# Causal mask of two narrow attentions: from mask products on TensorE to clears on POOL and additions on DVE

**Profile.** One profiled execution on the slowest core, in us unless ns is written; L12 is line 12 of the kernel. 1 busy time (PEld: TensorE's weight loads), 2 busy tenths in 40 slices (PEclk: granted clock), 3 DMA queues, 4 the chain that ended last, 5 costly groups with the idle time before them and its releaser, 6 DMA issues. The chain is left out here.

```text
span 3703.1 us, 47288 instructions
## 1 busy us (share of the span) xinstructions
PE 3326.8 (90%) x18478; PEld 1154.1 (31%) x18478; DVE 2373.8 (64%) x2977; ACT 2089.5 (56%) x2743; POOL 1481.6 (40%) x1018
## 2 busy tenths in 40 slices
PE   6889989888999998788888786999999999999987
PEld 3223323432333234111111153333333333333324
DVE  3766672246566623799999845766666666666624
ACT  2456565234654653799999742545455555555544
POOL 3534510022212000000000002888888888888880
PEclk7779988778998988555555576999999999999998
DMA  2000000000000000221212001000000010000000
GB/s 94 24 24 24 13 1 1 0 1 1 1 1 1 1 1 34 20 19 13 19 13 19 1 1 29 15 15 15 15 15 15 17 27 15 15 15 15 15 1 12
DMA packets 52511, 53.64 MB, mean 14 GB/s; under 512 B 41473, under 2 KB 42625, under 8 KB 51778
## 3 DMA queue, kind: packets, MB, share of 16 engines
q1 hardware_dynamic: 49698, 41.18, 6.2%
q0 software_dynamic: 2592, 9.44, 0.8%
HBM read 25.44 MB, written 4.19 MB: 8 GB/s over the span
## 5 line engine op out<-in xcount | busy, mean ns | idle before, releaser
L1621 POOL TENSOR_TENSOR wi_acc<-wi_acc,wi_pr 128x1024 f32<-128x1024 f32 x448 | 1054.3, 2353 | 148.4 <-ACT wi_pr L1815 99.8
L829 DVE TENSOR_REDUCE na_pmax<-ps 128x2 f32<-128x1024 f32 (+3 forms) x640 | 671.6, 1063 | 443.5 <-PE ps L658 222.1
L1815 ACT ACTIVATE wi_pr<-ps,d_undo 128x1024 f32<-128x1024 f32 x512 | 562.3, 1113 | 591.1 <-PE ps L1651 554.3
L1870 DVE TENSOR_REDUCE wi_pmax<-ps 128x1 f32<-128x512 f32 x1024 | 658.8, 686 | 353.1 <-PE ps L1693 352.3
L787 ACT ACTIVATE na_pr<-ps,n_undo 128x1024 f32<-128x1024 f32 (+3 forms) x640 | 617.1, 986 | 394.0 <-PE ps L639 231.2
L1194 PE MATMUL ps<-di_qs,di_ks 72*128 72x512 bf16 x1024 | 528.6, 620 | 85.8 <-ACT ps L1222 28.2
L1205 DVE TENSOR_REDUCE di_m_head<-ps 128x1 f32<-128x1024 f32 x512 | 580.6, 1211 | 15.2 <-PE ps L1194 15.2
L1222 ACT ACTIVATE ps<-ps,di_m_head 128x1024 f32<-128x1024 f32 x512 | 557.1, 1091 | 21.6 <-DVE di_m_head L1205 21.5
L1665 PE MATMUL ps<-wi_pr,wi_v 128*64 128x512 f32 x2048 | 494.4, 603 | 1.2 <-ACT wi_pr L1815 1.2
L683 PE MATMUL ps<-na_pr,na_vs 128*32 128x256 f32 (+1 forms) x4608 | 379.2, 416 | 10.9 <-ACT na_us L779 10.2
L1648 PE MATMUL ps<-wi_qq,wi_kk 128*128 128x512 f16 x1024 | 309.9, 384 | 6.8 <-ACT wi_pr L1815 5.9
(11 more groups left out here) (324 smaller groups left out, 3531.5 us busy)
## 6 DMA issues: line engine op xcount, KB each, us to landing
wi_qq<-wi_high SPq DMA_DIRECT2D x32, 256.0 KB, 4.3
bf_tu<-f_up POOLq DMA_DIRECT2D x9, 512.0 KB, 4.6
bf_td<-f_down POOLq DMA_DIRECT2D x9, 512.0 KB, 5.1
di_qs<-dq_parts SPq DMA_DIRECT2D x144, 32.0 KB
di_ks<-dk_parts SPq DMA_DIRECT2D x144, 32.0 KB
wi_kh<-wi_high SPq DMA_DIRECT2D x16, 256.0 KB, 3.1
wi_kk<-wi_high SPq DMA_DIRECT2D x16, 256.0 KB, 4.8
wi_kk<-wi_low SPq DMA_DIRECT2D x16, 256.0 KB, 4.7
```

What stands on the lines that cost most here:

```text
L829: nc.vector.tensor_reduce(pmax[:, u % 2, 2 * p:2 * p + 2, tile - CH * c, kc], pair(("m", 2 * n + x))[:, :, 0:m], AX.X, ALU.max).then_inc(m ...
L1621: nc.gpsimd.tensor_tensor(part, so_far, pr[:, n % RING, :], ALU.add).then_inc(summed.sem, 2 if t == 1 else 1)
L1815: nc.scalar.activation(pr[:, n % RING, :], ps[:, slot(n):slot(n) + 2, :].rearrange("p a b -> p (a b)"), ACT.Exp, scale=w["d_undo"][:, inde ...
L1870: nc.vector.tensor_reduce(pmax[:, 2 * j + n:2 * j + n + 1], bank(e + n), AX.X, ALU.max).then_inc(took_v.sem, 1)
```

**Old kernel.**

| what | before |
|---|---|
| median of 3 runs | 3704.88 us |
| the profiled execution's own time | 3704.84 us |
| its span in the profile | 3703.1 us |
| busy: PE, DVE, ACT, POOL | 3326.8, 2373.8, 2089.5, 1481.6 us |
| 50 to 460 us (most of attention "a"): PE, DVE, ACT, POOL busy; granted clock | 365.12, 262.39, 225.03, 187.63 us of 410; 0.81 |
| 760 to 1400 us (attention "b"): the same | 582.69, 355.83, 339.23, 100.21 us of 640; 0.88 |

**Reference program.**

```python
def _L0_attn_a_ref(x, ...):                      # block 1, kind "a"
    qkv = x @ in_proj_w.T + in_proj_b            # q, k, v as (b, s, 16, 8)
    scores = jnp.einsum('bqhd,bkhd->bhqk', q, k) * d ** (-0.5)
    scores = jnp.where(_mask(s)[None, None], -jnp.inf, scores)   # masked where key > query
    attn = jax.nn.softmax(scores, axis=-1)
    ctx = jnp.einsum('bhqk,bkhd->bqhd', attn, v).reshape(b, s, e)
    return ctx @ out_proj_w.T + out_proj_b

def _L0_attn_b_ref(x, ...):                      # block 3, kind "b": the same, with
    ...
    scores = jnp.einsum('bhid,bhjd->bhij', Q, K) / scale
    delta = jnp.einsum('bhie,bhje->bhij', QJ, jnp.tanh(K))
    scores = scores + lambda_attn * delta
    scores = jnp.where(causal, -jnp.inf, scores)
    ...
```

**Patch.** The mask products are gone from both the score steps and the maxima steps. After the exponentials of a diagonal score step, POOL sets the entries with key later than query to zero (`clear_future`), and the first `apply` of that step waits for it. For a diagonal maxima step DVE adds a row of the mask while it takes the maximum, one instruction per head in place of one per pair of heads. Some buffers are shared or moved, and the two mask tables become one.

```diff
+                def clear_future(n):
+
+                    pool.wait_ge(exped.sem, exped.base + 2 * (n + 1))
+                    at = pr[:, n % PRING, :, :, 0:P].rearrange("p a b m -> p (a b) m")
+                    nc.gpsimd.affine_select(out=at, in_=at, compare_op=ALU.is_ge, fill=0.0, base=0,
+                                            pattern=[[0, LANES], [1, P]], channel_multiplier=-1).then_inc(cleared.sem, 1)
...
                     if not busy and s >= 8:
                         next(steps, None)
+                    for n in s_now:
+                        if masked_step(n):
+                            clear_future(n)
...
-                    masked = t >= CH * c
...
-                                                  start=(x == 0), stop=(not masked and x == len(operands) - 1),
+                                                  start=(x == 0), stop=(x == len(operands) - 1),
                                                   tile_position=(LANE * l, 0))
-                    if masked:
-                        for i in range(2):
-                            mm = nc.tensor.matmul(out[:, i, 0:P], w["identb"][:, :], w["mask_kq"][:, :], start=False,
-                                                  stop=True)
...
-                    if masked:
-                        for i in range(2):
-                            mm = nc.tensor.matmul(out[:, i, m - P:m], w["identb"][:, :], w["mask_qk"][:, :], start=False,
-                                                  stop=True)
...
                     if half == 0:
                         pe.wait_ge(exped.sem, exped.base + 2 * (n + 1))
+                        if masked_step(n):
+                            pe.wait_ge(cleared.sem, cleared.base + len([m for m in range(n + 1) if masked_step(m)]))
...
-                    nc.vector.tensor_reduce(pmax[:, u % 2, 2 * p:2 * p + 2, tile - CH * c, kc], pair(("m", 2 * n + x))[:, :, 0:m],
-                                            AX.X, ALU.max).then_inc(max_out.sem, 1)
+                    if kc < c:
+                        nc.vector.tensor_reduce(pmax[:, u % 2, 2 * p:2 * p + 2, tile - CH * c, kc],
+                                                pair(("m", 2 * n + x))[:, :, 0:m], AX.X, ALU.max).then_inc(max_out.sem, 2)
+                        return
+                    for i, l in enumerate((2 * p, 2 * p + 1)):
+                        nc.vector.tensor_tensor_reduce(pair(("m", 2 * n + x))[:, i, 0:m], pair(("m", 2 * n + x))[:, i, 0:m],
+                                                       w["mask_row"][:, BANK - m:BANK], 1.0, LOWEST, ALU.add, ALU.max,
+                                                       pmax[:, u % 2, l, tile - CH * c, kc:kc + 1]).then_inc(max_out.sem, 1)
```

More of the change, by code:

```diff
@@ L27 @@
 MASKED = -1e30
+LOWEST = -3e38
 H = 16
@@ L98, in _ @@
             nc.gpsimd.memset(w["identh"][:, :], 0.0).then_inc(made.sem, 1)
-            nc.gpsimd.memset(w["mask_qk"][:, :], 0.0).then_inc(made.sem, 1)
-            nc.gpsimd.memset(w["mask_kq"][:, :], 0.0).then_inc(made.sem, 1)
             nc.gpsimd.memset(w["sel"][:, :], 1.0).then_inc(made.sem, 1)
+            nc.gpsimd.memset(w["mask_row"][:, :], 0.0).then_inc(made.sem, 1)
             nc.gpsimd.memset(w["start"][:, :], 0.0).then_inc(k.sig("di_kept").sem, 1)
-            pool.wait_ge(made.sem, made.base + 9)
+            pool.wait_ge(made.sem, made.base + 8)
             for name in ("ident", "identb", "identh"):
@@ L106, in _ @@
                                         base=0, pattern=[[-1, P]], channel_multiplier=1).then_inc(made.sem, 1)
[L108 to L111, removed]
+            nc.gpsimd.affine_select(out=w["mask_row"][:, BANK - P:BANK], in_=w["mask_row"][:, BANK - P:BANK],
+                                    compare_op=ALU.is_ge, fill=MASKED, base=0, pattern=[[-1, P]],
+                                    channel_multiplier=1).then_inc(made.sem, 1)
             nc.gpsimd.affine_select(out=w["sel"][:, :], in_=w["sel"][:, :], compare_op=ALU.is_ge, fill=0.0,
                                     base=0, pattern=[[-D, H]], channel_multiplier=1).then_inc(made.sem, 1)
-            pool.wait_ge(made.sem, made.base + 15)
+            pool.wait_ge(made.sem, made.base + 13)
             nc.gpsimd.affine_select(out=w["sel"][:, :], in_=w["sel"][:, :], compare_op=ALU.is_ge, fill=0.0,
@@ L120, in load_phase @@
     fed.passed(16)
-    made.passed(16)
+    made.passed(14)
     k.sig("di_kept").passed(1)
@@ L488, in narrow_attention @@
     scored, exped, applied, max_in, max_out = (k.sig(n) for n in ("na_scored", "na_exped", "na_applied", "na_max_in", "na_max_out"))
-    split, built, ctx_out, maxed, cut, parted = (
-        k.sig(n) for n in ("na_split", "na_built", "na_ctx_out", "na_maxed", "na_cut", "na_parted"))
+    split, built, ctx_out, maxed, cut, parted, cleared = (
+        k.sig(n) for n in ("na_split", "na_built", "na_ctx_out", "na_maxed", "na_cut", "na_parted", "na_cleared"))
     with ExitStack() as ctx:
@@ L504, in narrow_attention @@
             stage = [k.sb(f"na_stage{n}", [P, BANK], ctx=ctx)[:, :] for n in range(2)]
-            high = k.sb("na_high", [P, 2, BANK], F16, ctx=ctx)
             mparts = k.sb("na_mparts", [P, 2, CH, LANES, LANE], F16, ctx=ctx)[:, :, :, :, :]
@@ L509, in narrow_attention @@
             mparts = w["a_out"][:, :].bitcast(F16).rearrange("p (b i l r) -> p b i l r", b=2, i=CH, l=LANES)
-        pmax = k.sb("na_pmax", [P, 2, LANES, CH, CH], ctx=ctx)
-        nmax = k.sb("na_nmax", [P, 2, 2, LANES, CH], ctx=ctx)
+        if kind == "a":
+            pmax = k.sb("na_pmax", [P, 2, LANES, CH, CH], ctx=ctx)[:, :, :, :, :]
+            nmax = k.sb("na_nmax", [P, 2, 2, LANES, CH], ctx=ctx)[:, :, :, :, :]
+        else:
+            pmax = w["a_in"][:, 0:P].rearrange("p (b l i c) -> p b l i c", b=2, l=LANES, i=CH)
+            nmax = w["a_in"][:, P:P + P // 2].rearrange("p (b n l i) -> p b n l i", b=2, n=2, l=LANES)
         rd = k.sb("na_rd", [P, 2, CH * LANES], ctx=ctx)
@@ L530, in s_piece, with masked_step @@
             return u, units[u][0], c, t, q0, (c + 1) * BANK - q0
+        def masked_step(n):
+            u, t = s_steps[n]
+            return t >= CH * units[u][1]
         def m_piece(n):
@@ L548, in do_build @@
                     if kind == "a":
-                        hc = high[:, e % 2, :]
-                        nc.gpsimd.tensor_scalar(hc, at, pattern(f"c{side}"), 1.0, ALU.mult, ALU.mult).then_inc(split.sem, 1)
+                        nc.gpsimd.tensor_scalar(dst, at, pattern(f"c{side}"), 1.0, ALU.mult, ALU.mult).then_inc(split.sem, 1)
                         pool.wait_ge(split.sem, split.base + e)
-                        nc.gpsimd.tensor_tensor(dst, at, hc, ALU.subtract).then_inc(built.sem, 2)
+                        nc.gpsimd.tensor_tensor(dst, at, dst, ALU.subtract).then_inc(built.sem, 2)
                     elif side == "q":
@@ L623, in entry @@
                         who, n = ring[e - RING]
-                        out = exped if who == "s" else max_out
-                        pe.wait_ge(out.sem, out.base + n + 1)
+                        if who == "s":
+                            pe.wait_ge(exped.sem, exped.base + n + 1)
+                        else:
+                            pe.wait_ge(max_out.sem, max_out.base + 2 * (n + 1))
                     return pair(name)
@@ L655, in maxima @@
                     source = main if kind == "a" else pure
-                    masked = kc == c
                     for i, l in enumerate((2 * p, 2 * p + 1)):
                         mm = nc.tensor.matmul(out[:, i, 0:m], source["q"][rows(l), b, tile * P:(tile + 1) * P],
-                                              source["k"][rows(l), b, kc * BANK:kc * BANK + m], start=True,
-                                              stop=not masked, tile_position=(LANE * l, 0))
-                    if masked:
-                        for i in range(2):
-                            mm = nc.tensor.matmul(out[:, i, m - P:m], w["identb"][:, :], w["mask_qk"][:, :], start=False,
-                                                  stop=True)
+                                              source["k"][rows(l), b, kc * BANK:kc * BANK + m], start=True, stop=True,
+                                              tile_position=(LANE * l, 0))
                     mm.then_inc(max_in.sem, 1)
@@ L828, in reduce_pair @@
                     dve.wait_ge(max_in.sem, max_in.base + 2 * n + x + 1)
-                    nc.vector.tensor_reduce(pmax[:, u % 2, 2 * p:2 * p + 2, tile - CH * c, kc], pair(("m", 2 * n + x))[:, :, 0:m],
-                                            AX.X, ALU.max).then_inc(max_out.sem, 1)
+                    if kc < c:
[6 more added lines that the diff above has]
+                                                       pmax[:, u % 2, l, tile - CH * c, kc:kc + 1]).then_inc(max_out.sem, 1)
                 def join_maxima(u):
                     c = units[u][1]
-                    dve.wait_ge(max_out.sem, max_out.base + 2 * (last_m[u] + 1))
```

(8 more changed lines are left out.)

**Estimate beforehand.** The prediction took TensorE to set the pace in the diagonal slots of both narrow attentions. It summed 3705 - 90 (mask products) + 27 (short waits) + 52 (clears behind builds) = 3694 us, range 3640 to 3755 us.

**Effect.** Run time went up by 2.5%.

The changed kernel takes 3798.32 us (median of 4 runs, 3794.94 to 3800.67) against 3705.86 us for the kernel before in the same comparison: a ratio of 1.0247, 95% interval 1.0229 to 1.0264. It is slower by 92 us.

A forecast was written before the change was run, and what follows sets the result against it.

The forecast's parts named there:

- The mask products give back 90 us of some 120 us: Diagonal slots of both narrow attentions: removing 512 mask pairs of 0.22 us frees some 120 us of TensorE, 90 us felt.
- The share taken as felt: Three quarters of the mask products' time, 90 us, shortens the kernel; elsewhere the ring of banks waits for ScalarE or DVE.
- DVE's two instructions per pair take 1.4 us at 512 columns and are mostly hidden: Diagonal maxima steps: two instructions per pair take 1.4 us against 1.22 us, mostly hidden, with no term in the sum.
- The clear takes 0.6 us, and the product with the values waits 0.25 us for it in some 108 steps, 27 us: Diagonal score steps: `apply` waits about 0.25 us for POOL's 512-element clear in some 108 steps, adding 27 us.
- In about 20 steps the clear stands behind a build, 2.6 us each, 52 us: About 20 diagonal steps with a chunk built in the same slot: POOL clears after the build, `apply` waits 2.6 us, adding 52 us.
- The way to the other side: Rival: TensorE's clock drops for many microseconds after each of 20 long waits, about 3740 us; slower by over 0.2% had 0.39.

**Why the prediction was wrong.**

The prediction was 3694 us (3640 to 3755), slower by over 0.2% with a chance of 0.39; the kernel took 3798.3 us, beyond the range and on the other side. Its terms were the right ones, but the gain was smaller and each cost larger than it said. The runs give a sum that closes by construction, as each step is the difference of two medians: 3704.4 (before) - 67.5 + 7.1 + 44.2 + 110.1 = 3798.3 us.

- *The mask products give back 90 us of some 120 us.* With neither the clears nor the mask additions the kernel took 3636.9 us: 67.5 us. PE's busy time in the attentions fell by 110 us, but 48 us came back as idle time: what ended at ScalarE grew by 28 us, and what ended at DVE by 16 us. The share taken as felt was too high.
- *DVE's two instructions per pair take 1.4 us at 512 columns and are mostly hidden, so they stand at nothing in the sum.* Nearly so. A pair took 1.40 us in the trace (1088.30 to 1089.70), and the second instruction cost 7.1 us without clears (3644.0 less 3636.9) and 14 us with them (3798.3 less 3784.3).
- *The clear takes 0.6 us, and the product with the values waits 0.25 us for it in some 108 steps, 27 us.* The clear took 0.636 us, and there were 128, as forecast. Without a build ahead of them the clears cost 44.2 us: 3688.2 us with the clear ahead of the build less 3644.0 us with no clear at all. The mechanism was right, the forecast size a little over half of the measured one.
- *In about 20 steps the clear stands behind a build, 2.6 us each, 52 us.* This is the step that failed, by its size: it cost 110 us and not 52. There were 20 long waits, 19 of them with a build directly ahead of the clear, but of 3.6 us on the average (71.7 us in sum). The forecast let the product with the values start together with the build, as in a row of the kernel before (0.07 us apart). In all 19 waits PE's weight load stood ready 0.75 to 0.80 us before the build began, as the build waits for a chunk that PE itself has just fed and ScalarE has to deliver; that PE comes earlier because the mask products are gone fits this, but no run shows it by itself. And in six of them, in "b", the build of a key chunk has three instructions on POOL, 2.5 us in place of 1.9 us from its start to the clear. The waits also cost more than their own length, by the clock (the last step below). **The main cause of the measured loss is POOL's order: with the clear moved ahead of the build, and all work and waits kept, the kernel took 3688.2 us, 110 us less, and was faster than the kernel before (ratio 0.9954, 0.9939 to 0.9969).** The move also took the clear ahead of the butterfly instructions in "a", but the waits behind those fell only from 32 to 28 us, against 69 to 5 us behind the builds. In the trace POOL idles with the exponentials ready, since its next instruction waits for a chunk that has not come. The Trainium skill, "TensorE: Matmul & The Clock Gate", in the table at its head, states that the queue of GpSimdE is a strict FIFO; the trace agrees, with a clear that could have started at 863.63 us and started at 869.06.
- *The way to the other side: the clock falls after each of the 20 long waits, about 3740 us.* It was named, as a rival and not as a term of the sum, and priced too low. The granted clock of the two attentions fell from 0.81 to 0.73 and from 0.87 to 0.79. At 15 of the 20 waits it went to its lower level about the end of the wait (1.0 us before it to 1.6 us behind it); at the other five it was there already. After one such wait a projection took 2.08 us at 0.50 where it had taken 1.12 us at 1.00. Moving the clear ahead of the build took PE's busy time in the attentions from 1102.5 to 1064.6 us and its idle time from 287.3 to 230.4 us, with the same instructions. That the 38 us of busy time are the clock's is read from the traces (0.73 and 0.79 went to 0.77 and 0.81); no run held the clock and took the waits away, so that share is not shown by itself.

All four terms missed on the same side: 22.5 us of gain that was not there, 7.1 us for DVE, 17.2 us for the short waits and 58.1 us for the clears behind builds, together the 105 us between forecast and time. More than half is the last, in which the same 20 waits cost both their length and the clock behind them.

**What to carry to other kernels.**

When work moves from the engine that sets the pace to another, ask what stands in front of it in that engine's order, and what that in turn waits for: some 20 clears of 0.64 us each cost 110 us, chiefly because they stood behind builds of about 2 us whose input came from the same TensorE that waited for the clear. Put the short operation that the pacing engine waits for ahead of the long one that nobody needs yet. And price a long wait of TensorE with the slower products behind it, not by its own length alone.

**What the runs showed of the hardware.**

The addition with maximum, one instruction in the program, appears in the trace as two on DVE: a pass of 0.719 us at 512 columns and a read of the accumulator of 0.143 us; two heads took 1.40 us from the first start to the last end, as the second head's pass starts together with the first head's read. The Trainium skill, "VectorE: DVE Perf Modes", in its section on two Vector instructions with no wait between them, states that an operation which writes out its accumulator is two instructions, the main one and an accumulator read; the trace agrees, with 512 passes and 512 reads on that line.

A select on POOL of 512 elements per partition took 0.636 us (128 of them), where one of 128 took 0.29 us in the kernel before.

TensorE's granted clock did not gain from less work here: with 1024 products fewer and neither clears nor their waits it went from 0.81 and 0.87 to 0.79 and 0.82, while PE idled for 48 us more in those stretches.
